# Four-layer kernel on eight cores: the context is loaded and projected first, the tokens' keys and values use plain fp32, and the last layers' products stand in a new order

## Chip, cores and metric

One Trainium2 chip, all eight cores, each with its own four sequences of 64 tokens. There is no traffic between cores. The metric is the device time of the slowest core, in microseconds (us). Differences of under about 0.2% are within what this kernel's measurement can tell.

## What is computed

x is 32 sequences x 64 tokens x 256, a context of the same shape goes with it, and four layers are added to x in turn:

```
x = x + attn0(layernorm(x), ctx)     # 16 query heads of 128, 4 key/value heads; rms_norm and rope on
                                     # q and k, rms_norm alone on the context's keys; causal on own tokens,
                                     # context keys all visible; out @ wo
x = x + ffn0(layernorm(x))           # sum of 8 matrices 256x256, divided by sqrt(8), plus bias
x = x + attn1(layernorm(x), ctx, seg_id)   # latent attention, 16 heads; a key k is seen where
                                     # seg_id-8 <= k <= seg_id ("segment mask")
x = x + ffn1(layernorm(x))           # small causal attention @ A gives mod = 0.1*tanh(..);
                                     # gate = silu(h@Win.T + mod*(h@A) @ B), up = h@Wup.T,
                                     # (gate*up) @ Wdown.T, plus its own input (residual)
```

## The kernel before

A core has 256 tokens as two tiles of 128 (t = 0, 1), each tile two sequences. All work is in one program in which each engine has a list of calls in an order written out by hand (POOL from L426, ACT from L756, DVE from L1140, PE from L1674, SP's loads from L274). Engines wait for each other by counting semaphores only; each runs its own list strictly in order, so what is queued behind a waiting instruction waits too.

**Stage one (to about 53 us).** SP issues x, ctxT, wk_ctx, wk, the first column group of wq, wv_ctx, wv, the other three groups, wo, and small tables. ACT's queue issues `first` (identity, masks, rope tables) and three small norm weights (L513 to L516). The projections are twelve "chunks" (L63): context keys c, own keys s, four query groups q for each t. `project(j)` (L1279) makes a chunk of 128x512 in one of two PSUM banks `q_ps`. Where an operand is an fp32 activation, it is split in a rounded part (hi, type fp32r) and a rest (lo), and `matmul3` (L108) makes lo*hi + hi*lo + hi*hi in three fast passes; a chunk takes six. ACT rounds wk, wv and two groups of wq (L547 to L554), DVE rounds the other two (L953), and DVE takes the rests (L936, L950). For the context's products plain fp32 is used, each `pe.matmul` of it being two records in the trace. `values(n)` (L1301) makes the values.

After a chunk: ACT squares it (`square`, L560), DVE scales the mean (`mean_squares`, L940), POOL takes the power -1/2 (`chunk_rms`, L346), DVE multiplies (`chunk_norm`, L960), and for all but the context chunks DVE makes two rope products (`rope`, L971), which POOL adds (`rope_add`, L353). PE transposes (`transpose_chunk`, L1316), ACT copies (`transposed_out`, L580). A query group then goes through `scores0` (PE), `max0` (DVE), `exp0` (ACT), `invert0` (DVE), `normalize` (POOL), `transpose_probs` (PE), `probs_out` (ACT), `attend0` and `project_out0` (PE). The keys of layer 2 (`keys2`, `keys2_out` L639, `rope_keys2` on DVE L1025 and on POOL L387, `transpose_keys2`) and folded weights (`fold_queries`, `fold_values`) lie between. `segment_mask` (L1032), seven small DVE instructions that need only loaded data, stands behind `chunk_norm(4)`. `scores0(u)` needs the same PSUM bank as `exp0(u-1)`, so it waits for it.

**Last layer (from about 142 us).** It has four score blocks (w = 0..3, `scores3`, `attend3` L1593, `transpose_probs(12..15)`), two of each t. The normed input of t = 1 comes late: `add_out(1)`, `norm_stats`, `norm_x`, `rms_rows` on DVE, then PE's `transpose_x(3, 1)`, then `x_high(3, 1)` on ACT, `queries_keys3(1)` on PE. The gated product has four half rows m (m = 0, 1 of t = 0): `up(m)`, `gate(m)`, `modulate(m)`, six passes each for up and gate. `up(0)` and `up(1)` share one bank, so `up(1)` waits for `up_out(0)` (ACT). The order is in part:

```
            up(0)
            transpose_probs(13)
            transpose_x(3, 1)
            up(1)
            queries_keys3(1)
            ...
            scores3(3)
            gate(0)
            transpose_probs(14)
```

`wb_high` (ACT, L732) and `wb_low` (DVE, L1104) split the matrix B that `modulate` uses.

Of the kernel before, what the change touches and what calls it, by code (L numbers as in the profile page):

```python
# [21 lines left out]
P = 128  # L22
# [10 lines left out]
G = 4  # L33
# [29 lines left out]
CHUNKS = [("c", 0, 0), ("s", 0, 0), ("q", 0, 0), ("q", 0, 1), ("q", 0, 2), ("c", 1, 0), ("s", 1, 0),  # L63
# [11 lines left out]
SEMAPHORES = """ctx_in x_in tables_in ident_in vc_in ks_in vs_in wq_in0 wq_in1 wq_in2 wq_in3 wo_in0 wo_in1 wo_in2  # L75
wo_in3 fac_in0 fac_in1 late_in wqr_in mla_q_in mla_v_in seg_in mod_in wb_in wg_in wd_in stored
halves_done masks_done tables_done kshi_done vshi_done kslo_done vslo_done wqhi_done wqhi2_done wqlo_done
# [38 lines left out]
def program(nc, dram):  # L116
    with ExitStack() as ctx:
# [20 lines left out]
        wks_hi, wvs_hi = kv_arena("wks_hi", 2048, [P, CK, QW], F32R), kv_arena("wvs_hi", 4096, [P, CK, QW], F32R)  # L138
        wks_lo, wvs_lo = kv_arena("wks_lo", 3072, [P, CK, QW], F32R), kv_arena("wvs_lo", 5120, [P, CK, QW], F32R)
        wks_raw, wvs_raw = kv_arena("wks_raw", 3072, [P, CK, QW]), kv_arena("wvs_raw", 5120, [P, CK, QW])  # L140
# [45 lines left out]
        first = sb("first", [P, 2 * P + SEQ + 2 * HD])  # L186
        ident, raw_mask = columns(first, 0, [P]), columns(first, P, [P + SEQ])
        cos_t, sin_t = columns(first, 2 * P + SEQ, [HD]), columns(first, 2 * P + SEQ + HD, [HD])
# [15 lines left out]
        bad = xT_f[:].rearrange("p c t n -> p (c t n)")[:, 0:2 * TT * SEQ].rearrange("p (a t k) -> p a t k", a=2, t=TT)  # L204
# [48 lines left out]
        up_banks, gate_banks = [q_ps[0], q_ps[0], qT_ps[:], n_ps[:]], [q_ps[0], q_ps[1], q_ps[0], q_ps[1]]  # L253
# [16 lines left out]
        def _(sp):  # L270
# [13 lines left out]
            weights(wvc[:], "wv_ctx", s["vc_in"])  # L284
            weights(wvs_raw[:], "wv", s["vs_in"])
# [40 lines left out]
        def _(pool):  # L326
            pool.memset(vdiag[:], 0.0).then_inc(s["tables_done"], 1)

            def rms_tables():

                pool.wait_ge(s["ident_in"], 16)
                pool.wait_ge(s["tables_in"], 3 * 16)
# [98 lines left out]
            rope_add(1)  # L431
# [7 lines left out]
            chunk_rms(6)  # L439
            rope_keys2()  # L440
            chunk_rms(7)
# [70 lines left out]
        def _(act):  # L512
            act.dma_start(first[:], dram["first"]).then_inc(s["ident_in"], 16)  # L513
            act.dma_start(norm_w[:, 0], dram["q_norm_w"].partition_broadcast(P)).then_inc(s["tables_in"], 16)
            act.dma_start(norm_w[:, 1], dram["k_norm_w"].partition_broadcast(P)).then_inc(s["tables_in"], 16)
            act.dma_start(kw_d[:], dram["k_norm_w"].rearrange("(p a) -> p a", a=1)).then_inc(s["tables_in"], 16)  # L516
# [5 lines left out]
            def x_high(layer, t):  # L522
# [3 lines left out]
                if layer == 0:  # L526
                    act.activation(xT_hi[:, :, t], src, ACT.Copy).then_inc(of("xhi_done", t), 1)
                    return
# [1374 lines left out]
```

## Time and profile before

| | |
|---|---|
| time, median of 3 runs | 186.67 us (186.61 to 186.79) |
| the profiled execution's own time | 186.26 us |
| its span (first to last instruction, slowest core) | 184.4 us |
| spans of the eight cores | 180.1 to 184.4 us |
| busy in the span: PE, DVE, ACT, POOL | 157.2, 103.0, 98.6, 91.1 us |
| mean granted TensorE clock, slowest core | 0.981 |

Busy time of PE is that of matmuls, which are pipelined: the duration of one runs past the start of the next. So the cost of a run of matmuls is the distance between starts, not the sum of durations. In a timeline a row gives the start, the duration of the group, engine, line, operation, what it writes and reads, the count, and in brackets the idle time of the engine before it and what ended it.

### The profile page before, as it was taken

Reading aid. Unit: us, or ns where it says so; the run is one execution under the profiler, and the core shown is the slowest. Engines: PE = TensorE matmul, PEld = TensorE weight load, DVE = VectorE, ACT = ScalarE, POOL = GpSimd, SP = SyncE. Lnnn points to the kernel's source line nnn. Section 1 sums busy time; section 2 is a strip of 40 time slices with the busy share of each in tenths; the row PEclk is TensorE's granted clock in tenths of the full one; section 3 lists DMA queues with packets and bytes.
Section 4 is the critical chain, followed back from the end, with each engine's and each line's share of the span. In section 5 each row is a group of like instructions: output and inputs, shape, how many; then the busy total and the mean of one; then the engine's idle time right before and its main releaser. Section 6 shows DMA issues by size and latency. Waiting matters only on the chain. (4 is left out here: it accounts for less than half of the span.)

```text
span 184.4 us, 3262 instructions; the slowest of 8 cores (180.1 to 184.4 us)
## 1 busy us (share of the span) xinstructions
PE 157.2 (85%) x1090; PEld 121.4 (66%) x1090; DVE 103.0 (56%) x230; ACT 98.6 (53%) x307; POOL 91.1 (49%) x96
## 2 busy tenths in 40 slices
PE   0075989888899999999989977998999589999993
PEld 0031556476787976999779655777777378777793
DVE  0432487999678664533415675367543820548761
ACT  2014677589778588566327564445846335324430
POOL 1206405666964979796409997367243730042000
PEclk9999999999999999999999999999999957999999
DMA  4879999407993321289671000000000000000001
GB/s 101 181 220 290 219 344 305 107 2 238 309 297 127 119 59 41 73 201 298 244 221 52 2 0 0 4 2 4 0 0 4 0 0 0 4 0 0 0 26 36
DMA packets 10896, 19.03 MB, mean 103 GB/s; under 512 B 1200, under 2 KB 7664, under 8 KB 10496
## 3 DMA queue, kind: packets, MB, share of 16 engines
q1 hardware_dynamic: 10304, 18.39, 33.8%
q10 hardware_dynamic: 576, 0.43, 1.7%
q8 instruction: 9, 0.15, 0.3%
q14 instruction: 7, 0.06, 0.1%
HBM read 18.56 MB, written 0.26 MB: 102 GB/s over the span
## 5 line engine op out<-in xcount | busy, mean ns | idle before, releaser
L372 POOL TENSOR_TENSOR prob<-prob,s_inv 128x512 f32<-128x512 f32 x16 | 18.1, 1134 | 26.7 <-DVE s_inv L1012 24.5
L351 POOL TENSOR_TENSOR rs<-ms,minus_half 128x4 f32<-128x4 f32 x12 | 14.2, 1180 | 10.4 <-DVE ms L945 10.1
L359 POOL TENSOR_TENSOR qr<-qc,qs 128x512 f32<-128x512 f32 x10 | 12.7, 1272 | 6.6 <-DVE qs L979 6.6
L618 ACT ACTIVATE probT<-t_ps 128x512 f32<-128x512 f32 x16 | 9.5, 596 | 11.5 <-PE t_ps L1370 11.4
L1396 PE MATMUL out_ps<-wo,att 128*128 128x256 f32 x64 | 15.2, 381 | 0.0
L569 ACT ACTIVATE sq<-q_ps 128x128 f32<-128x128 f32 x48 | 12.7, 288 | 4.8 <-PE q_ps L113 4.5
L1396 PEld LDWEIGHTS out_ps<-wo,att 128*128 128x128 f32 x64 | 11.5, 190 | 1.6 <-issue 0.4
L605 ACT ACTIVATE prob<-s_ps,s_bias 128x128 f32<-128x128 f32 x32 | 11.3, 375 | 2.1 <-DVE s_bias L987 2.0
L1370 PE MATMUL t_ps<-first,prob 128*128 128x128 f32 x64 | 9.9, 277 | 1.7 <-POOL prob L372 1.7
L396 POOL TENSOR_TENSOR qf<-qc,qs 128x256 f32<-128x256 f32 x8 | 6.0, 753 | 10.8 <-DVE qs L1070 10.8
L977 DVE TENSOR_TENSOR qc<-qn,cos_w 128x512 f32<-128x512 f32 x10 | 9.3, 926 | 2.8 <-POOL qr L359 2.8
L569 ACT ACTIVATION_READ_ACCUMULATOR sq<-q_ps 128x1 f32 x48 | 10.5, 220 | 0.0
L1343 PE MATMUL n_ps<-first,xn 128*128 128x128 f32 x10 | 2.3, 313 | 9.6 <-DVE xn L922 9.6
L415 POOL TENSOR_TENSOR wg_lo<-wg_raw,wg_hi 128x512 fp32r<-128x512 f32 x8 | 10.2, 1278 | 0.0
L379 POOL TENSOR_TENSOR fsum<-fsum,fac 128x512 f32<-128x512 f32 x7 | 8.9, 1272 | 2.5 <-DMA fac<-in_factors 2.5
L1370 PEld LDWEIGHTS t_ps<-first,prob 128*128 128x128 f32 x64 | 7.4, 140 | 3.7 <-POOL prob L372 2.3
L968 DVE TENSOR_TENSOR qn<-q_ps,rs 128x512 f32<-128x512 f32 x12 | 8.2, 685 | 2.5 <-POOL rs L351 1.5
L612 ACT ACTIVATE prob<-sq 128x512 f32<-128x512 f32 x8 | 5.0, 630 | 8.4 <-DVE sq L1004 8.3
L344 POOL TENSOR_TENSOR rstd<-var,minus_half 128x1 f32<-128x1 f32 x8 | 4.6, 571 | 9.4 <-DVE var L918 9.4
L111 PE MATMUL q_ps<-wq_hi,xT_lo 128*128 128x512 f32 x16 | 7.4, 462 | 1.8 <-DVE qn L968 0.9
L1010 DVE TENSOR_REDUCE s_sum<-prob 128x8 f32<-128x512 f32 x8 | 5.5, 685 | 6.0 <-ACT prob L612 6.0
L1001 DVE TENSOR_REDUCE s_max<-s_ps 128x8 f32<-128x512 f32 x8 | 5.5, 689 | 5.7 <-PE s_ps L1589 4.2
(244 smaller groups left out, 451.2 us busy)
## 6 DMA issues: line engine op xcount, KB each, us to landing
mla_v<-in_mla_v SPq DMA_DIRECT2D x1, 2560.0 KB, 16.9
wq_raw<-in_wq SPq DMA_DIRECT2D x4, 512.0 KB, 16.9
wo<-in_wo SPq DMA_DIRECT2D x4, 512.0 KB, 13.9
fac<-in_factors SPq DMA_DIRECT2D x7, 256.0 KB, 2.8
mla_q<-in_mla_q SPq DMA_DIRECT2D x1, 1280.0 KB, 7.5
mod_w<-in_mod_w SPq DMA_DIRECT2D x1, 1024.0 KB, 6.6
wg_raw<-in_w_upT SPq DMA_DIRECT2D x1, 1024.0 KB, 10.7
wg_raw<-in_w_inT SPq DMA_DIRECT2D x1, 1024.0 KB, 12.7
```

Source lines behind the costliest of these rows:

```text
L351: pool.tensor_tensor(rs[:, j % 2], ms[:, j % 2], minus_half[:, 0:G], ALU.pow).then_inc(s["rs_done"], 1)
L359: pool.tensor_tensor(qr[:, n % 2], qc[:], qs[:], ALU.add).then_inc(s["radd_done"], 1)
L372: pool.tensor_tensor(p, p, along(s_inv[:, v % 2, 0:blocks], 2, 512 // blocks), ALU.mult).then_inc(s["pn_done"], 1)
L379: pool.tensor_tensor(fsum[:], fsum[:], fac[:, r % 2], ALU.add).then_inc(s["fadd_done"], 1)
L415: pool.tensor_tensor(wg_lo[:, row, cols], wg_raw[:, row, cols], wg_hi[:, row, cols].bitcast(F32), ALU.subtract).then_inc(s["wglo_done"], 1)
L569: last = act.activation(sq[:, g], q_ps[j % 2][:, g * HD:(g + 1) * HD], ACT.Square, accum_out=ss[:, j % 2, g:g + 1])
L605: last = act.activation(prob[:, b, k * P:(k + 1) * P], s_ps[:, k * P:(k + 1) * P], ACT.Exp, bias=s_bias[:, b, k:k + 1], accum_out=s_sum[:, ...
L618: act.activation(probT[:, v % 2], t_ps[:], ACT.Copy).then_inc(s["pt_done"], 1)
L968: dve.tensor_tensor(qn[:, j % 2], q_ps[j % 2].rearrange("p (g d) -> p g d", g=G), along(rs[:, j % 2], 2, HD), ALU.mult).then_inc(s["qn_don ...
L977: dve.tensor_tensor(qc[:], qn[:, j % 2], along(cos_w[:, k], 1, G), ALU.mult)
L1370: last = pe.transpose(t_ps[:, k * P:(k + 1) * P], prob[:, v % 2, k * P:(k + 1) * P], ident[:])
L1396: last = pe.matmul(out_ps[:, t * D:(t + 1) * D], att0[:, u % 2, h], wo[:, g * HPG + h], start=g == 0 and h == 0, stop=g == G - 1 and h == ...
```

## The change

1. **Loads.** ctxT goes first on SP, wk_ctx in two halves with a semaphore each, then wv_ctx, wk, wq group 0, `first` (now with the norm weights in it), wv, the rest. x and the identity go on ACT's queue. One load of 361 KB takes the place of four.
2. **Start of PE.** Sixteen matmuls 128x256 on a zeroed tile (`warm_array`), then both context key chunks (`project_context`), then the transposes of x.
3. **Own keys and values in plain fp32**, with x copied as fp32 too (`x_high`); no rounding of wk and wv. All four groups of wq are rounded by DVE (`query_high`), none by ACT. Chunks are renumbered, chunk 2 gets bank `n_ps`.
4. **Order in stage one.** `masks` on DVE goes behind `x_low` and waits for the later `first`; `keys2_out` on ACT goes behind `exp0(0)`; on PE `fold_queries(0)` goes behind `transpose_probs(0)`; `segment_mask` goes from behind `chunk_norm(4)` to between `rope(11)` and `max0(5)`, and its scratch tile leaves xT_f.
5. **Last layer.** `up(1)` gets its own bank; `up(1)` and `gate(0)` go ahead of `transpose_x(3, 1)`. `wb_high` and `wb_low` go behind the work of t = 1. `attend3` writes its two sequences to PSUM partitions 0 and 32 and alternates between them; `tanh` becomes two instructions.

```
-CHUNKS = [("c", 0, 0), ("s", 0, 0), ("q", 0, 0), ("q", 0, 1), ("q", 0, 2), ("c", 1, 0), ("s", 1, 0),
+CHUNKS = [("c", 0, 0), ("c", 1, 0), ("s", 0, 0), ("q", 0, 0), ("q", 0, 1), ("q", 0, 2), ("s", 1, 0),
...
+            def warm_array():
+                pe.wait_ge(s["halves_done"], 1)
+                for _ in range(16):
+                    pe.matmul(n_ps[:, 0:TOK], modT[:, 0:P], modT[:], start=True, stop=True, skip_group_check=True)
+            def project_context():
+                pe.wait_ge(s["ctx_in"], 16)
+                for c in range(CK):
+                    pe.wait_ge(s[f"kc_in{c}"], 16)
+                    for t in range(TT):
+                        last = pe.matmul(q_ps[t], cT[:, c, t * P:(t + 1) * P], wkc[:, c], start=c == 0, stop=c == CK - 1)
...
-                        hi, lo = wks_hi, wks_lo
+                        last = pe.matmul(chunk_bank(j), xT_f[:, c, t], wks[:, c], start=c == 0, stop=c == CK - 1)
...
             rope(11)
+            segment_mask()
             max0(5)
...
-                for q in range(SPT):
-                    for k in range(PAIRS):
-                        last = pe.matmul(o_ps[0:RA, t * P + q * SEQ:t * P + (q + 1) * SEQ], ...
+                for k in range(PAIRS):
+                    for q in range(SPT):
+                        last = pe.matmul(o_ps[32 * q:32 * q + RA, t * P + q * SEQ:t * P + (q + 1) * SEQ], ...
...
             up(0)
+            up(1)
             transpose_probs(13)
+            gate(0)
             transpose_x(3, 1)
-            up(1)
             queries_keys3(1)
...
             scores3(3)
-            gate(0)
             transpose_probs(14)
...
             probs_out(12)
-            wb_high()
             exp1(13)
             up_out(0)
             probs_out(13)
             down_high(2)
+            up_out(1)
             x_high(3, 1)
-            up_out(1)
             down_high(3)
             queries3(1)
             ha_out(1)
+            wb_high()
             u_out(1)
...
             invert1(13)
-            wb_low()
             add_out(1, "out_ready", 12)
...
             keys3(1)
+            wb_low()
             modulation(0)
```

The orders of stage one after the change, up to the ninth chunk (behind that, but for `segment_mask`, they are as before):

```
ACT, stage one (new order)
    x_high(0, 0), x_high(0, 1), square(0), square(1), values_out(0), square(2), values_out(1),
    square(3), transposed_out(0), transposed_out(1), square(4), values_out(2), transposed_out(2),
    values_out(3), square(5), transposed_out(3), key_weights, square(6), rope_query_weights,
    transposed_out(4), square(7), exp0(0), keys2_out, square(8), transposed_out(5), keys2T_out
DVE, stage one (new order)
    x_low(0, 0), x_low(0, 1), masks, query_high(0), query_low(0), mean_squares(0), mean_squares(1),
    query_high(1), chunk_norm(0), query_low(1), chunk_norm(1), mean_squares(2), query_high(2),
    chunk_norm(2), rope(2), query_low(2), mean_squares(3), chunk_norm(3), mean_squares(4), rope(3),
    chunk_norm(4), query_high(3), mean_squares(5), rope(4), query_low(3), chunk_norm(5),
    mean_squares(6), rope(5), max0(0), chunk_norm(6), rope_query_weights, mean_squares(7),
    rope_keys2, rope(6), invert0(0), chunk_norm(7)
PE, stage one (new order)
    warm_array, project_context, transpose_x(0, 0), transpose_x(0, 1), values(0), values(1),
    project(2), project(3), transpose_chunk(0), values(2), transpose_chunk(1), project(4), values(3),
    transpose_chunk(2), project(5), fold_key_weights, transpose_chunk(3), project(6), scores0(0),
    keys2, transpose_chunk(4), project(7), project(8), transpose_chunk(5), scores0(1),
    transpose_keys2, transpose_probs(0), fold_queries(0), project(9)
```

## Rows read from the trace of the kernel before

**Rows 1.** Busy time by stretch: length, then each engine, PE clock, DMA share, GB/s
```profile
24.00:40.00 16.00, 13.19 (x57) 8.85 (x56) 14.34 (x28) 11.74 (x44) 7.98 (x6) 1.00 0.65 197
53.00:86.00 33.00, 32.84 (x219) 27.27 (x218) 18.76 (x38) 23.65 (x98) 25.96 (x24) 1.00 0.46 134
142.10:171.30 29.20, 25.93 (x216) 20.60 (x216) 15.28 (x32) 11.29 (x27) 8.47 (x8) 0.88 0.00 1
148.30:151.00 2.70, 2.70 (x8) 2.22 (x9) 0.61 (x2) 0.90 (x3) 0.96 (x1) 0.50 0.00 0
151.00:157.00 6.00, 6.00 (x42) 5.16 (x40) 0.42 (x1) 3.45 (x10) 0.00 (x0) 0.74 0.00 0
```

**Rows 2.** Timeline of ACT, two roundings that wait for their load
```profile
17.62 1.06 ACT L520 ACTIVATE wq_hi<-wq_raw 128x1024 fp32r<-128x1024 f32 x1 [1.54 <-DMA wq_raw<-in_wq]
...
24.54 1.06 ACT L520 ACTIVATE wq_hi<-wq_raw 128x1024 fp32r<-128x1024 f32 x1 [0.92 <-DMA wq_raw<-in_wq]
```

**Rows 3.** Timeline of PE in stage one
```profile
22.48 1.88 PE L1308 MATMUL o_ps<-wvc,cT 128*128 128x512 f32 x4
...
49.58 1.49 PE L1429 MATMUL n_ps<-mla_q 128*96 128x64 f32 x16
51.01 0.66 PE L1370 MATMUL t_ps<-first,prob 128*128 128x128 f32 x4
51.42 0.48 PE L111 MATMUL q_ps<-wq_hi,xT_lo 128*128 128x512 f32 x1
...
52.91 1.03 PE L1382 MATMUL o_ps<-probT,vals 128*128 128x256 f32 x4
```

**Rows 4.** Groups by line and shape: busy us, mean ns, idle before and releaser
```profile
L351 POOL TENSOR_TENSOR rs<-ms,minus_half 128x4 f32<-128x4 f32 x12 | 14.2, 1180 | 10.4 <-DVE ms L945 10.1
L359 POOL TENSOR_TENSOR qr<-qc,qs 128x512 f32<-128x512 f32 x10 | 12.7, 1272 | 6.6 <-DVE qs L979 6.6
...
L968 DVE TENSOR_TENSOR qn<-q_ps,rs 128x512 f32<-128x512 f32 x12 | 8.2, 685 | 2.5 <-POOL rs L351 1.5 <-PE qT_ps L1329 1.0
...
L938 DVE TENSOR_TENSOR wq_lo<-wq_raw,wq_hi 128x1024 fp32r<-128x1024 f32 x4 | 5.3, 1334 | 1.4 <-ACT wq_hi L520 1.3
```

**Rows 5.** Timeline of DVE in stage one
```profile
29.44 1.28 DVE L955 CAST wq_hi<-wq_raw 128x1024 fp32r<-128x1024 f32 x2
...
32.49 0.69 DVE L977 TENSOR_TENSOR qc<-qn,cos_w 128x512 f32<-128x512 f32 x1
33.10 0.42 DVE L978 TENSOR_TENSOR qs<-qn,sin_w 128x256 f32<-128x256 f32 x1
...
52.17 0.68 DVE L987 TENSOR_REDUCE s_bias<-s_ps 128x4 f32<-128x512 f32 x1
```

**Rows 6.** Timeline around the segment mask, and at its new place: DVE, POOL, PE
```profile
38.56 0.63 DVE L1035 CAST seg<-seg_i 128x2 f32<-128x2 int32 x1
...
40.20 0.29 DVE L1042 TENSOR_TENSOR seg_mask<-xT_f 128x128 bf16<-128x128 f32 x1
...
75.59 0.69 DVE L987 TENSOR_REDUCE s_bias<-s_ps 128x4 f32<-128x512 f32 x1
...
75.62 1.27 POOL L359 TENSOR_TENSOR qr<-qc,qs 128x512 f32<-128x512 f32 x1 [1.30 <-DVE qs L979]
...
78.06 0.18 DVE L995 RECIPROCAL s_inv<-s_sum 128x4 f32<-128x4 f32 x1 [1.77 <-ACT prob L605]
...
78.42 1.05 PE L1357 MATMUL s_ps<-keysT,qT 128*128 128x128 f32 x8
```

**Rows 7.** Timeline of the last layer, and one row of layer 2's scores: ACT, DVE, PE
```profile
103.52 1.15 PE L1516 MATMUL s_ps<-keysT,q2T 128*64 128x64 f32 x32
...
142.09 1.07 PE L1603 MATMUL o_ps<-probT,u_pairs 128*16 128x64 f32 x16
...
143.56 1.22 DVE L1107 TENSOR_TENSOR wb<-wb,wb 16x1024 fp32r<-16x1024 f32 x1
...
148.28 0.66 PE L1343 MATMUL n_ps<-first,cT 128*128 128x128 f32 x2 [1.88 <-DVE cT L1082]
```

More of the change, by code:

```diff
@@ L439, in _ @@
             chunk_rms(6)
+            rope_add(5)
+            chunk_rms(7)
             rope_keys2()
-            chunk_rms(7)
             rope_add(6)
@@ L568, in square @@
                 for g in range(G):
-                    last = act.activation(sq[:, g], q_ps[j % 2][:, g * HD:(g + 1) * HD], ACT.Square, accum_out=ss[:, j % 2, g:g + 1])
+                    last = act.activation(sq[:, g], chunk_bank(j)[:, g * HD:(g + 1) * HD], ACT.Square, accum_out=ss[:, j % 2, g:g + 1])
                 last.then_inc(s["sq_done"], 1)
@@ L1142, in _ @@
             norm_x(0, 0)
-            masks()
             norm_x(0, 1)
@@ L1146, in _ @@
             x_low(0, 1)
-            key_low()
+            masks()
+            query_high(0)
             query_low(0)
@@ L1150, in _ @@
             mean_squares(1)
+            query_high(1)
             chunk_norm(0)
-            value_low()
+            query_low(1)
             chunk_norm(1)
-            query_low(1)
-            rope(1)
             mean_squares(2)
             query_high(2)
-            query_high(3)
+            chunk_norm(2)
+            rope(2)
             query_low(2)
-            chunk_norm(2)
             mean_squares(3)
-            rope(2)
             chunk_norm(3)
-            query_low(3)
             mean_squares(4)
@@ L1167, in _ @@
             chunk_norm(4)
-            segment_mask()
+            query_high(3)
             mean_squares(5)
             rope(4)
+            query_low(3)
             chunk_norm(5)
             mean_squares(6)
+            rope(5)
             max0(0)
+            chunk_norm(6)
             rope_query_weights()
-            chunk_norm(6)
+            mean_squares(7)
             rope_keys2()
-            mean_squares(7)
             rope(6)
@@ L1309, in values @@
                 else:
-                    pe.wait_ge(of("xlo_done", t), 1)
-                    pe.wait_ge(s["vslo_done"], 1)
+                    pe.wait_ge(of("xhi_done", t), 1)
+                    pe.wait_ge(s["vs_in"], 16)
                     for c in range(CK):
-                        last = matmul3(pe, out, (xT_hi[:, c, t], xT_lo[:, c, t]), (wvs_hi[:, c], wvs_lo[:, c]), c == 0, c == CK - 1)
+                        last = pe.matmul(out, xT_f[:, c, t], wvs[:, c], start=c == 0, stop=c == CK - 1)
                 last.then_inc(s["v_ready"], 1)
@@ L1600, in attend3 @@
                 pT = probT[:, v % 2].rearrange("p (g n) -> p g n", g=PAIRS)
-                for q in range(SPT):
-                    for k in range(PAIRS):
-                        last = pe.matmul(o_ps[0:RA, t * P + q * SEQ:t * P + (q + 1) * SEQ], u_pairs[:, SPT * t + q, PAIRS * half + k],
-                                         pT[:, k, q * SEQ:(q + 1) * SEQ], start=half == 0 and q == 0 and k == 0,
-                                         stop=half == 1 and k == PAIRS - 1, skip_group_check=True)
+                for k in range(PAIRS):
+                    for q in range(SPT):
+                        last = pe.matmul(o_ps[32 * q:32 * q + RA, t * P + q * SEQ:t * P + (q + 1) * SEQ],
+                                         u_pairs[:, SPT * t + q, PAIRS * half + k], pT[:, k, q * SEQ:(q + 1) * SEQ],
+                                         start=half == 0 and k == 0, stop=half == 1 and k == PAIRS - 1, skip_group_check=True)
                 last.then_inc(s["pv_ready"], 1)
@@ L1672, in down @@
                 last.then_inc(s["down_ready"], 1)
+            warm_array()
+            project_context()
             transpose_x(0, 0)
             transpose_x(0, 1)
-            project(0)
-            project(1)
             values(0)
@@ L1879, in layout @@
                 same_head=c["same_head"], small=np.concatenate([norms, c["quarter"]], 1))
-    a.update(first=np.concatenate([c["ident"], c["masks"], c["cos_t"], c["sin_t"]], 1),
+    nw = [np.asarray(inputs[f"L0_xattn_{n}_norm_w"]) for n in ("q", "k")]
+    a.update(ident=c["ident"],
+             first=np.concatenate([c["masks"], c["cos_t"], c["sin_t"]] + [np.tile(w, (P, 1)) for w in nw] + [nw[1][:, None]], 1),
              late=np.concatenate([late[n] for n in LATE], 1),
```

138 lines of the change are left out of this document (61 added, 77 removed).

## The prediction

> **What bounds the kernel now.** First the busy time by stretch. From 53 to 86 us PE is busy 32.84 of 33.00 us [rows 1]: there it sets the time, and what comes late to it there is not made up. In front of that it isn't PE: from 24 to 40 us it lacks 2.8 of 16 us while DVE is busy 14.34 [rows 1]. The last layer (142.1 to 171.3) is the second weak stretch: PE is busy 25.93 of 29.20 us and its granted clock is 0.88 of full on average, 0.50 from 148.3 to 151.0 (1.2 GHz) and 0.74 in the next 6 us [rows 1], behind two idle pieces, the second 1.88 us before `transpose_x(3, 1)` [rows 7]. The timelines then say what each stretch waits for. So the change is costed in three places: what it does to PE's arrival at 53 us, what it inserts in 53 to 86, and what it takes from 142 to 171.
>
> **Head, until PE has made the ninth projection (project(9) ends at 52.91 [rows 3]).** The bytes in front of the second group of wq are nearly the same (4,009 KB by the shapes against 4,000), so it lands at 24.5 as now, the first at about 18.3, and `first`, with 2,985 KB up to it, at about 20 (between 2,464 KB at 17.62 and 4,000 KB at 24.54 [rows 2]).
>
> PE's own work: four products in plain fp32 take 1.88 us where six fast passes take 1.49 (51.42 to 52.91) [rows 3], 0.4 more in each of four products. That and the warm-up matmuls lie beside PE's idle time (it has nothing to do between `project(2)`, about 20.6, and `chunk_norm(0)`, about 25.8), so I cost them at nothing; without that cover they are 1.6 us. The context first gains nothing for the same reason: what waits is DVE.
>
> DVE: `masks` now waits for `first` until 20, then group 0 is rounded and split by 22.5, then `query_high(1)` waits for its load to 24.5, with `mean_squares` done and `chunk_norm(0)` queued behind it. From there to `max0(1)` the list holds 8 `chunk_norm` at 0.69 [rows 4], 6 `rope` at 1.35 (0.69 and twice 0.42, overlapping) [rows 5], 3 `query_low` at 1.33 [rows 4], 3 `query_high` at 0.64 (two took 1.28) [rows 5], `rope_query_weights` at 1.3 (nearly the size of a `query_low`), `max0` at 0.68, and small ones for 1.7: 5.5 + 8.1 + 4.0 + 1.9 + 1.3 + 0.7 + 1.7 = 23.2 us. On top come waits for POOL, which needs 1.18 and 1.27 for each chunk [rows 4]: walking the lists I get 0.9, 1.5, 0.6 and 0.7 for chunks 2 to 5 and 0.8 at `rope_keys2`, 4.5 together. So `max0(1)` starts at 52.2. Before it starts at 52.17 [rows 5]. What DVE is spared (the rests of wk and wv, the mask's 1.9 us) pays for the two roundings it takes over and the 5 us later start. **DVE comes out even.**
>
> PE's order does not. Before, `fold_queries(0)` (49.58 to 51.01, 1.43 us) fills PE while `prob(0)` is normalized [rows 3]. Now it stands behind `transpose_probs(0)`. `keys2_out` is behind `exp0(0)` on ACT, so DVE's and POOL's `rope_keys2` come later, and POOL's list has them ahead of `normalize(0)`: by the walk `prob(0)` is ready at about 51.6, 0.6 later. PE idles, then still has the fold to do: 1.43 + 0.6 = **2.0 us later** at project(9). The bounds of this term: -1.5 if POOL and DVE get through the head sooner than I walk (each of the 4.5 us of waits is a guess), +3.5 if `first` and group 1 land later by that much.
>
> **Middle: the segment mask.** At its old place it takes 38.56 to 40.49, 1.93 us [rows 6]. Its new place is between `rope(11)`, ending at 75.5, and `max0(5)`, which starts at 75.59 [rows 6]. `max0(5)` feeds `exp0(5)`, done at 78.06 (its `invert0` starts then), and `scores0(6)` starts on PE at 78.42 [rows 6]: 0.36 us of slack. PE is full there, so 1.93 - 0.36 = **1.5 us later**. Lower bound 0 (if DVE is ahead of PE by then); the upper one is in the second rival. Moving the mask out of stage one is in the even sum above.
>
> **Last layer.** Three terms.
> 1. Clock: 2.70 x 0.50 + 6.00 x 0.26 = 2.9 us are lost to the lower clock [rows 1]. `up(1)` and `gate(0)`, each six passes (1.4 us), need only t = 0 and fill the time until `transpose_x(3, 1)`. The chain to it gets shorter by `wb_low`, 1.22 us on DVE [rows 7], and about 0.95 of `wb_high` on ACT ahead of `exp1(13)`. PE reaches the transpose at about 147.8 without a pause, so the clock stays up: -2.9.
> 2. `attend3`: 16 passes in 1.07 us from one set of array columns [rows 7]. The scores of layer 2 alternate between two sets and do 32 passes of the same 64 columns in 1.15 [rows 7], so 16 take 0.57: 4 x 0.50 = -2.0. Bounds: 0 and -2.0.
> 3. Idle time: 3.3 us are there now (29.20 - 25.93 [rows 1]). They go, and new ones come: about 0.5 between `transpose_x(3, 1)` and the copy of its result, 0.4 at `up(2)`, since `wb_high` now stands ahead of `u_out(1)` on ACT, 1.1 at `transpose_probs(14)`, which has lost the cover of `gate(0)` and waits behind `wb_low` and `modulation(0)` on DVE, and 1.1 at the last two blocks. Sum 3.1, so -0.2. The second instruction of `tanh` costs 0.2 of ACT, which waits anyway: nothing.
>
> Together **-5.1 us**; bounds -2.5 (half the clock loss stays, `attend3` gains nothing) and -6.
>
> The Trainium skill (TensorEngine Tiling, Performance Considerations, Instruction Overhead) says that each matmul has an overhead of about 60 cycles and that a dimension already small gives no tiling factor; by it `attend3` with its 64 moving columns would gain nothing, and the sum would be 2.0 higher, 187.1. The rows of the scores speak for the gain.
>
> **Sum.** 2.0 + 1.5 - 5.1 = -1.6 us. The profiled execution took 186.26 us, so 184.7 for it; it lies 0.4 under the median of the runs, 186.67. I predict 186.67 - 1.6 = 185.1 us.
>
> **Rivals.**
> - *The head is not late* (25%). For it: DVE has 3 us less to do, and I guessed its waits. Against: `query_high(1)` can't start before 24.5. If `prob(0)` is there when PE asks, the fold costs nothing by its place: head 0 to -1.5. 186.67 - 0.8 + 1.5 - 5.1 = 182.3 us.
> - *The mask is cut up by POOL: slower than before* (20%). The cast of two columns at the head of the mask took 0.63 us, a reciprocal of four 0.18 [rows 6]: something held it, and the POOL instruction just ahead ended there. At the new place POOL has `rope_add(11)` from 75.62 [rows 6], `factor(5)`, `normalize(4)` and `factor(6)` back to back, four of about 1.27. If each of them gets between two of the seven small instructions, the mask takes 1.4 + 4 x 1.2 = 6.2 us instead of 1.9, and `scores0(6)` stands 5.8 us instead of 1.5; if two or three do, 3 to 4 more. Taking three: 185.1 + 3.6 = 188.7 us. It decides as soon as it adds more than 1.6. The Trainium skill (SBUF — State Buffer, Who interferes with whom) states that of a VectorE instruction that uses the shared port pair and a GpSimd instruction the one that starts first holds the pair and the other blocks fully; the 0.63 us agrees with it. Against: the four middle ones ran back to back at the old place.
> - *The last layer gives back less* (8%). If PE still pauses before the transpose and the clock falls, half the 5.1 goes: 187.7 us.
> - *Nothing comes of it* (2%): 186.7 us.
> - The forecast has 45%; its own range is 184.0 to 186.2.
>
> About 0.2% (0.4 us) is what the measurement can tell from no change. Faster by more: nearly all of the forecast and of the first rival, 0.45 x 0.95 + 0.24 = 0.67; slower: the mask, the last layer, 0.26; within: 0.07. The range that leaves out 2 in 10 goes from 181.5 (head -1.5 and small gains) to 188.6 (mask with nearly three cuts).
>
> **What would show it.** Head: `max0(1)` near 52, the ninth projection ending near 55 with PE idle ahead of `transpose_probs(0)`; if it ends before 53, the first rival. Middle: the distance from the first to the last of the mask's seven instructions, 1.9 or more than 4, and PE's wait ahead of `scores0(6)`. Last layer: granted clock 1.00 from 148 on, 16 passes of `attend3` in about 0.55, `transpose_act(1)` ending 24 us, not 29, behind the first `attend3`. If PE's clock dips anywhere else, as behind the new pause at 47 to 51, the sum is off by up to 2 us. The whole is wrong if stage one moves by more than 4 us either way.

## The result and the profile after

The changed kernel takes 190.51 us, median of four runs (189.37 to 191.59), beside 186.64 us for the kernel before in the same comparison (four runs, 186.12 to 186.79). The ratio is 1.021, 95% interval 1.014 to 1.028: **slower by 3.9 us**, where 185.1 us was forecast. The profiled execution took 190.08 us, its slowest core (core 6) spans 188.3 us. Some executions of every version are in a slower state, most of them with a lower granted clock on the cores of one die; medians here are over all executions, ratios leave those out.

To see where the time went, cut the span at three instructions of TensorE that stand in the same order in both kernels: the first `attend0`, the fifth, and the first `attend3`. The pieces are the head, the middle, what lies between, and the last layer (to the end of TensorE's last product). Medians over the eight cores of the profiled executions, in us:

| | head | middle | between | last layer |
|---|---|---|---|---|
| before | 52.1 | 29.8 | 60.07 | 38.4 |
| after | 54.4 | 34.9 | 60.07 | 34.1 |
| difference | +2.4 | +5.1 | 0 | -4.2 |
| forecast | +2.0 | +1.5 | 0 | -5.1 |

From the slowest core before (core 0) to the slowest after (core 6) it is +3.24, +5.81, -0.02 and -5.39, 3.64 together. So one term is far off, the middle.

Stretches of the kernel after (core 6, as all its rows below): length, then busy time of each engine, TensorE's granted clock, DMA share, GB/s.

```profile
40.00:53.00 13.00, 8.21 (x46) 6.64 (x46) 9.62 (x21) 6.86 (x33) 7.74 (x9) 0.84 0.98 340
53.00:62.00 9.00, 8.85 (x59) 7.74 (x57) 4.97 (x10) 6.12 (x29) 5.07 (x5) 0.86 0.09 32
62.00:86.00 24.00, 19.91 (x127) 15.59 (x128) 16.09 (x28) 14.06 (x54) 16.47 (x15) 1.00 0.27 79
86.00:100.00 14.00, 14.00 (x77) 12.50 (x77) 4.79 (x14) 7.22 (x25) 6.41 (x8) 0.88 0.46 187
...
145.00:160.00 15.00, 14.21 (x117) 11.11 (x116) 6.47 (x16) 7.62 (x16) 6.44 (x7) 1.00 0.00 1
```

The stretch that was full before [rows 1] now lacks 4.1 us between 62 and 86, and behind it the granted clock is 0.88. In the last layer the clock is 1.00, as forecast. **The middle**, VectorE's timeline (with `max0(5)` as the last row):

```profile
78.04 0.16 DVE L1020 CAST seg<-seg_i 128x2 f32<-128x2 int32 x1
78.23 1.26 DVE L1021 TENSOR_SCALAR seg_lo<-seg 128x2 f32<-128x2 f32 x1
79.52 1.22 DVE L1024 TENSOR_SCALAR bad<-late,seg 128x64 f32<-128x64 f32 x1
80.66 1.08 DVE L1025 TENSOR_SCALAR bad<-late,seg_lo 128x64 f32<-128x64 f32 x1
81.66 1.30 DVE L1024 TENSOR_SCALAR bad<-late,seg 128x64 f32<-128x64 f32 x1
82.88 0.24 DVE L1025 TENSOR_SCALAR bad<-late,seg_lo 128x64 f32<-128x64 f32 x1
83.16 0.29 DVE L1027 TENSOR_TENSOR seg_mask<-bad 128x128 bf16<-128x128 f32 x1
83.37 0.68 DVE L972 TENSOR_REDUCE s_bias<-s_ps 128x4 f32<-128x512 f32 x1
```

and GpSimd's over the same time:

```profile
78.20 1.27 POOL L361 TENSOR_TENSOR qr<-qc,qs 128x512 f32<-128x512 f32 x1 [1.30 <-DVE qs L964]
79.42 1.27 POOL L381 TENSOR_TENSOR fsum<-fsum,fac 128x512 f32<-128x512 f32 x1
80.64 1.04 POOL L374 TENSOR_TENSOR prob<-prob,s_inv 128x512 f32<-128x512 f32 x1
81.64 1.26 POOL L381 TENSOR_TENSOR fsum<-fsum,fac 128x512 f32<-128x512 f32 x1
```

Read them in pairs: each of four small instructions ends 0.02 to 0.06 us behind one of GpSimd's (79.49 and 79.47, 80.74 and 80.69, 81.74 and 81.68, 82.96 and 82.90). An instruction of 0.17 to 0.25 us lasts 1.1 to 1.3, on every one of the eight cores. The mask takes 5.4 us instead of 1.93 [rows 6], and `max0(5)` behind it starts at 83.37. TensorE then:

```profile
85.73 1.54 PE L1354 MATMUL s_ps<-keysT,qT 128*128 128x128 f32 x8 [4.09 <-ACT prob L597]
...
87.28 1.06 PE L1367 MATMUL t_ps<-ident,prob 128*128 128x128 f32 x4
```

It waits 4.09 us, and then `scores0(6)` takes 1.54 instead of 1.05 us [rows 6] and the transposes 1.06 instead of 0.60: the granted clock falls to half at about 86.4 and is full again from 89.8. The pause is 4.1 us; the low clock makes the other 1.7 of the 5.8 (14 us at a mean of 0.88 above lose 1.7).

**The head**, TensorE's timeline after:

```profile
47.66 0.41 PE L1416 MATMUL n_ps<-ident,kv 128*128 128x128 f32 x2 [1.40 <-POOL kv L391]
50.53 1.11 PE L1367 MATMUL t_ps<-ident,prob 128*128 128x128 f32 x4 [2.46 <-POOL prob L374]
51.44 2.71 PE L1426 MATMUL n_ps<-mla_q 128*96 128x64 f32 x16
53.91 0.77 PE L111 MATMUL q_ps<-wq_hi,xT_lo 128*128 128x512 f32 x1
...
56.15 1.02 PE L1379 MATMUL o_ps<-probT,vals 128*128 128x256 f32 x4
```

Against [rows 3]: two pauses, 1.40 and 2.46 us, and behind them the transposes, the fold (2.71 against 1.49) and most of the projection at half clock. `max0(1)` started at 51.69, 0.5 us earlier than before on its slowest core.

The head differs between cores by up to 4 us, in both kernels, with the landing of the loads. A measure without that: from VectorE's first `wq_lo` to the first `attend0` it is 33.4 us before (median, 32.5 to 34.8) and 36.8 after (36.1 to 37.2). Below this is called **the head's length**.

**The last layer**, TensorE's timeline after, beside [rows 7]:

```profile
151.12 0.63 PE L1602 MATMUL o_ps<-probT,u_pairs 128*16 128x64 f32 x16
...
156.41 0.38 PE L1340 MATMUL n_ps<-ident,cT 128*128 128x128 f32 x2
157.26 2.05 PE L1552 MATMUL q_ps<-xT_f,wqk_s 128*128 128x128 f32 x16 [0.47 <-ACT xT_f L538]
...
174.07 0.66 PE L1654 MATMUL q_ps<-ident,act_f 128*128 128x128 f32 x4
```

No pause ahead of `transpose_x(3, 1)` (156.41), 16 passes of `attend3` in 0.63 us instead of 1.07, and `transpose_act(1)` ends 23.6 us behind the first `attend3`.

### The profile page after: what moved, and what is told of

It is laid out like the page before. It is cut to its first block and busy times, and to the rows that moved or that the text cites. A ratio compares the mean times of both kernels' runs of the same rounds, so it can differ in the third digit from the quotient of the medians.

```text
span 188.3 us, 3275 instructions; the slowest of 8 cores (184.2 to 188.3 us)
## 1 busy us (share of the span) xinstructions
PE 160.7 (85%) x1098; PEld 123.7 (66%) x1098; DVE 106.4 (57%) x230; ACT 95.7 (51%) x307; POOL 90.8 (48%) x96
## 5 line engine op out<-in xcount | busy, mean ns | idle before, releaser
L374 POOL TENSOR_TENSOR prob<-prob,s_inv 128x512 f32<-128x512 f32 x16 | 17.1, 1068 | 31.6 <-DVE s_inv L997 19.6
L361 POOL TENSOR_TENSOR qr<-qc,qs 128x512 f32<-128x512 f32 x10 | 13.5, 1352 | 3.8 <-DVE qs L964 3.8
L561 ACT ACTIVATE sq<-q_ps 128x128 f32<-128x128 f32 x44 | 11.6, 282 | 5.9 <-PE q_ps L113 5.2
L1367 PE MATMUL t_ps<-ident,prob 128*128 128x128 f32 x64 | 10.8, 296 | 4.3 <-POOL prob L374 4.3
L1354 PE MATMUL s_ps<-keysT,qT 128*128 128x128 f32 x64 | 9.0, 286 | 4.1 <-ACT prob L597 4.1
L1367 PEld LDWEIGHTS t_ps<-ident,prob 128*128 128x128 f32 x64 | 8.1, 151 | 6.3 <-POOL prob L374 5.0
L1354 PEld LDWEIGHTS s_ps<-keysT,qT 128*128 128x128 f32 x64 | 8.3, 197 | 5.3 <-issue 4.9
L561 ACT ACTIVATION_READ_ACCUMULATOR sq<-q_ps 128x1 f32 x44 | 9.3, 211 | 0.0
L953 DVE TENSOR_TENSOR qn<-q_ps,rs 128x512 f32<-128x512 f32 x11 | 7.5, 682 | 3.0 <-POOL rs L353 3.0
L1379 PE MATMUL o_ps<-probT,vals 128*128 128x256 f32 x32 | 8.4, 385 | 0.0
```

Source lines behind the costliest of these rows:

```text
L361: pool.tensor_tensor(qr[:, n % 2], qc[:], qs[:], ALU.add).then_inc(s["radd_done"], 1)
L374: pool.tensor_tensor(p, p, along(s_inv[:, v % 2, 0:blocks], 2, 512 // blocks), ALU.mult).then_inc(s["pn_done"], 1)
L561: last = act.activation(sq[:, g], chunk_bank(j)[:, g * HD:(g + 1) * HD], ACT.Square, accum_out=ss[:, j % 2, g:g + 1])
L1354: pe.matmul(s_ps[:, k * P:(k + 1) * P], qT[:, b, q, 2 * h:2 * h + 2].rearrange("p h t -> p (h t)"), keysT[:, SPT * t + q, g], start=k == 0 ...
L1367: last = pe.transpose(t_ps[:, k * P:(k + 1) * P], prob[:, v % 2, k * P:(k + 1) * P], ident[:])
```

## The experiments

Every version computes all that the kernel before computes. Times are medians; pieces are medians over the eight cores of the profiled execution, as in the table above. The pieces tell more than the times, since the head alone moves a run by 1 to 2 us from one execution to the next.

### The segment mask: four runs

**mask_quiet**, the mask where VectorE has slack and GpSimd little to do:

```diff
 rope(11)
-segment_mask()
 max0(5)
 invert0(5)
 max0(6)
+segment_mask()
```

> The changed kernel, but segment_mask stands behind max0(6), where VectorE has 3 us without work and GpSimd, behind factor(7), none. Theory A (GpSimd's instructions cut the mask up, and the pause of TensorE that this makes also halves its clock): from project(9) to attend0(4) the changed kernel took 34.92 us against 29.11 before; these 5.8 go, the seven instructions take 1.9 to 3 us, and the time is 190.5 - 5.8 = 184.7 us, ratio 0.990 to the kernel before. Rival B (the mask costs 1.5 as forecast, and the rest of the 5.8 comes from the state in which the head leaves TensorE, clock and lateness): 190.5 - 1.5 = 189.0 us, ratio 1.013.

Measured: 185.44 us, ratio 0.991 (0.986 to 0.996). The middle is 28.9 us instead of 34.9, on every core without TensorE's wait. VectorE's first and last of the seven (core 6):

```profile
84.49 0.64 DVE L1020 CAST seg<-seg_i 128x2 f32<-128x2 int32 x1
...
86.15 0.29 DVE L1027 TENSOR_TENSOR seg_mask<-bad 128x128 bf16<-128x128 f32 x1
```

1.95 us. Theory A holds, B falls: the place of the mask was worth all of the middle's loss. On five of the eight cores the piece between is 60.75 instead of 60.07. The traces of just these five show a smaller case of the same thing: one of the small instructions is again as long as a `factor` of GpSimd that runs beside it (core 1; 0.17 us on core 6), and TensorE then waits 0.5 us ahead of `transpose_x` for VectorE's `xn`, the normed input. On the other three cores that `factor` waited longer for its load (1.44 us on core 3) and stretched none of them.

```profile
81.26 1.19 DVE L1021 TENSOR_SCALAR seg_lo<-seg 128x2 f32<-128x2 f32 x1
```

**mask_back**, the mask behind `chunk_norm(4)` again, its old place:

> The changed kernel, but segment_mask stands behind chunk_norm(4) again, in the first stage as before. Theory A: the 5.8 us of the middle go; in the first stage the mask costs between 0 (project(9) waits for GpSimd's normalize(0), and VectorE has slack towards it) and 1.9 us (VectorE sets the head, as I wrote): 184.7 to 186.6 us, ratio 0.990 to 1.000. The difference to mask_quiet is the price of the mask in the first stage. Rival B: 189.0 to 190.9.

Measured: 186.70 us, ratio 0.9995 (0.996 to 1.004). Middle 28.9, between 60.07, head's length 37.2 (36.8 to 40.0) against 36.4 in mask_quiet. So VectorE has less slack in the first stage than the mask is long: it costs 0.9 us there in the median. Three cores lie 2.4 to 3.6 us above the median of mask_quiet, more than the 1.9 us of the mask; why is not shown. The loss of the middle goes here too.

**adds_moved**, the mask as changed, two of GpSimd's four instructions beside it moved behind `normalize(5)`:

```diff
 rope_add(11)
-factor(5)
 normalize(4, 4)
-factor(6)
 normalize(5, 4)
+factor(5)
+factor(6)
```

> The changed kernel with the mask where it is, but factor(5) and factor(6) of GpSimd stand behind normalize(5), so that beside the mask GpSimd has only rope_add(11) and normalize(4), two instructions in place of four. If GpSimd's instructions are what stretches the mask, each by one of them: 5.4 - 2 x 1.2 = 3.0 us from first to last, the pause of TensorE ahead of scores0(6) falls from 4.1 to 1.7 us, and with a part of the clock loss the time is 190.5 - 2.4 to 190.5 - 4 = 186.5 to 188.1 us. Rival (VectorE's own waits between dependent small instructions make it long at this place): mask 5.4 us and 190.5 us as before.

VectorE and TensorE of its core 1:

```profile
77.09 1.26 DVE L1021 TENSOR_SCALAR seg_lo<-seg 128x2 f32<-128x2 f32 x1
78.39 0.99 DVE L1024 TENSOR_SCALAR bad<-late,seg 128x64 f32<-128x64 f32 x1
79.29 0.24 DVE L1025 TENSOR_SCALAR bad<-late,seg_lo 128x64 f32<-128x64 f32 x1
...
79.89 0.29 DVE L1027 TENSOR_TENSOR seg_mask<-bad 128x128 bf16<-128x128 f32 x1
```

```profile
82.47 1.63 PE L1354 MATMUL s_ps<-keysT,qT 128*128 128x128 f32 x8 [1.95 <-ACT prob L597]
```

Two of the small instructions are long, not four; the mask takes 3.3 us (3.0 expected) and the pause is 1.95 to 1.98 on all eight cores (1.7 expected). That is the direct test of the mechanism: the mask gets shorter by about one GpSimd instruction for each that is taken away, and VectorE's own waits are not it. The time stayed at 190.57 us (ratio 1.023, 1.015 to 1.032), a miss: the middle fell to 31.2 us, but the piece between grew to 61.1 us (median, up to 63.5). GpSimd now comes late to what is queued behind its `factor` calls, the last of which waits for its load; the power -1/2 that VectorE needs for `xn` is among it, and TensorE waits for `xn` ahead of `transpose_x` on seven cores, 0.6 to 3.2 us. GpSimd and TensorE of core 2:

```profile
89.14 1.26 POOL L381 TENSOR_TENSOR fsum<-fsum,fac 128x512 f32<-128x512 f32 x1 [3.87 <-DMA fac<-in_factors]
...
92.51 0.41 PE L1340 MATMUL n_ps<-ident,xn 128*128 128x128 f32 x2 [3.21 <-DVE xn L913]
```

A part of the gain was given back one stage later. (The profiled execution took 187.95 us, 2.1 less than that of the changed kernel, so the pieces show a gain that the median of the runs does not.)

**mask_alone**, the kernel before with only the mask moved:

> The kernel before, with one edit of the change alone: segment_mask taken from behind chunk_norm(4) and put behind rope(11). Theory A: the middle is 5.8 us longer, the head at most 1.9 shorter: 190.6 to 192.4 us, ratio 1.021 to 1.031. My forecast of this term, 1.5 us: 186.2 to 188.1 us, ratio 0.998 to 1.008.

The middle is 36.1 us against 29.8, with the same wait of 4.07 to 4.58 us on all eight cores; the profiled execution spans 190.9 us against 184.4 before. That execution took 192.67 us; the other three took 201.7 to 201.9, and no ratio came out of the four. In the one that can be compared, the mask's move loses 6 us without any other part of the change, above even the 192.4 of theory A.

### The head: five runs, all but one on top of mask_quiet

**fold_first**, TensorE's old order:

```diff
-transpose_probs(0)
 fold_queries(0)
+transpose_probs(0)
```

> The run mask_quiet (185.4 us) with one more edit: on TensorE fold_queries(0) stands ahead of transpose_probs(0) again. In the changed kernel the first attend0 begins 38.5 us behind the mask's first cast on each core, and 4.4 us behind max0(1), against 0.7 before. Theory (the fold has lost the wait that hid it, and runs at half clock behind the pause): it runs in the pause, 1.4 to 2.7 us, and what is behind runs at the full clock: first attend0 3 us earlier, 182.4 us, ratio 0.977. Rival (prob(0) itself is what is late, and the low clock only passes to the next instructions): 1.0 to 1.5 us, 184 to 184.4.

Measured: 182.97 us, ratio 0.977 (0.970 to 0.983). The head's length falls from 36.4 to 34.3 us: 2.0 us, between the two expectations. The fold now starts in the pause, but the low clock had not gone: on four cores the fold itself takes 2.2 to 2.8 us (2.67 on core 2), on the other four it runs at full clock (1.54 us on core 3) and the clock falls behind it, at the transposes (1.12 there).

**prob_first**, TensorE's order as changed, but `prob(0)` earlier:

```diff
 # VectorE
+invert0(0)
 rope_keys2()
 rope(6)
-invert0(0)
 # GpSimd
+normalize(0, 4)
 rope_keys2()
 rope_add(6)
-normalize(0, 4)
```

> mask_quiet with other edits, TensorE's order left as in the changed kernel: invert0(0) stands ahead of rope_keys2 on VectorE, and normalize(0) ahead of rope_keys2 and rope_add(6) on GpSimd. exp0(0) is done at 44.7, VectorE is without work until 46.05 and GpSimd until 46.68, so prob(0) is normalized by 46.3 instead of 50.5. If its lateness is the cause of the pause ahead of transpose_probs(0), TensorE goes there by 48.1, fold and project(9) follow at full clock, and the first attend0 comes up to 4 us earlier: 181.4 us, ratio 0.972. If something else comes last there (kv normalized later by 1.0 on GpSimd, max0(1)), it is 1 to 2 us: 184 us.

Measured: 181.42 us, ratio 0.967 (0.959 to 0.975). Head's length 31.4 us, 4.9 less than mask_quiet. TensorE (core 2):

```profile
45.63 0.41 PE L1416 MATMUL n_ps<-ident,kv 128*128 128x128 f32 x2 [1.40 <-POOL kv L391]
45.88 0.60 PE L1367 MATMUL t_ps<-ident,prob 128*128 128x128 f32 x4
46.61 1.54 PE L1426 MATMUL n_ps<-mla_q 128*96 128x64 f32 x16
```

The second pause is gone, and with it the low clock, on all eight cores (1.00 from 43 to 52 us). The middle gives 1.1 us back (30.1 against 28.9). This version beats both kernels, with the fold still at its new place.

**keys_out_first**, `keys2_out` ahead of `exp0(0)` on ScalarE:

> mask_quiet with keys2_out ahead of exp0(0) on ScalarE, as it was before the change relative to it. VectorE waited 1.82 us for it, with rope_keys2, rope(6) and normalize(0) behind it. If this place makes prob(0) late: keys2_out is done 1.3 us earlier, normalize(0) starts at 48.1 instead of 49.4, and the first attend0 comes 1.4 us earlier, 184.0 us. If exp0(0), now 1.3 us later, takes it all back: no change, 185.4.

Measured: 184.27 us, ratio 0.978 (0.973 to 0.982); the median names none of the four runs, 182.28, 182.40, 186.15 and 186.69, and the ratio is that of the first two. The head's length has two values: 32.2 to 32.5 us on five cores, 35.6 to 36.0 on three. TensorE of core 0 and of core 1, the same piece of each:

```profile
46.70 0.66 PE L1367 MATMUL t_ps<-ident,prob 128*128 128x128 f32 x4 [1.38 <-POOL prob L374]
47.20 1.49 PE L1426 MATMUL n_ps<-mla_q 128*96 128x64 f32 x16
...
47.58 1.11 PE L1367 MATMUL t_ps<-ident,prob 128*128 128x128 f32 x4 [1.38 <-POOL prob L374]
48.49 2.71 PE L1426 MATMUL n_ps<-mla_q 128*96 128x64 f32 x16
```

and the granted clock (column behind the engines') from 48 to 52 us on core 0 and on core 1:

```profile
48.00:52.00 4.00, 4.00 (x30) 3.58 (x29) 2.23 (x5) 3.27 (x18) 3.28 (x3) 1.00 0.64 182
...
48.00:52.00 4.00, 4.00 (x23) 3.81 (x22) 1.56 (x6) 1.36 (x4) 2.25 (x2) 0.50 0.90 275
```

The two cores have the same instructions and the same waits (1.26 us ahead of `scores0(1)`, then 1.38), and differ here in the clock: 1.0 or 0.5 of full (2.4 or 1.2 GHz). From `transpose_probs(0)` to the first `attend0` it is 3.28 us on core 0 (46.70 to 49.98) and 6.09 on core 1 (47.58 to 53.67). That prices the low clock by itself, 2.8 us, twice the pause in front of it. This shows too that `keys2_out` behind `exp0(0)` was part of the lateness: TensorE's wait for `kv` (1.40) is gone and the one for `prob(0)` fell from 2.45 to 1.38, while a new one of 1.26 came ahead of `scores0(1)`, as `exp0(0)` is now later. On the five cores the head gained 4 us, on the three 0.4 to 0.7; 1.4 or nothing had been expected.

**fold_alone**, the kernel before with only the fold moved behind the transposes:

> The kernel before with one edit in the head: fold_queries(0) behind transpose_probs(0). My forecast costs the place of the fold at its own 1.43 us: 188.0 us, ratio 1.008. If the pause that it leaves also halves the clock for transpose, fold and part of project(9), as in the changed kernel (2.71 instead of 1.49 for the fold, 2.24 instead of 1.5 for the projection), 1.4 + 1.2 + 0.7 + 0.4 = 3.7 us: 190.3 us, ratio 1.020.

TensorE of core 6:

```profile
50.98 0.66 PE L1370 MATMUL t_ps<-first,prob 128*128 128x128 f32 x4 [1.26 <-POOL prob L372]
51.47 1.50 PE L1429 MATMUL n_ps<-mla_q 128*96 128x64 f32 x16
```

Measured: 187.42 us, ratio 1.003 (0.999 to 1.007). From `max0(1)` to the first `attend0` it takes 2.11 us instead of 0.73: the 1.4 us of the forecast, at full clock. The time itself does not tell this from no change. So the trace shows the step rightly priced for the kernel before; in the changed one the longer pauses add to it and the clock falls.

**keys_fold**, keys_out_first and fold_first together:

> keys_out_first with fold_queries(0) ahead of transpose_probs(0) as well. In keys_out_first five cores ran the pauses of 1.26 and 1.38 us at full clock (first attend0 32.3 us behind the first rounding rest of wq) and three fell to half (36). If the fold fills the second pause, all eight stay at full clock and the fold's time is hidden: 31 to 31.5 us on every core, spans of the three slow cores 4 us shorter, 181.0 us, ratio 0.970. If the first pause (1.26) alone lets the clock fall, some cores still take 34 to 36 and the time is that of keys_out_first, 183 to 184.

TensorE of core 4:

```profile
47.35 1.54 PE L1426 MATMUL n_ps<-mla_q 128*96 128x64 f32 x16 [0.57 <-ACT keysT L646]
48.73 0.61 PE L1367 MATMUL t_ps<-ident,prob 128*128 128x128 f32 x4
```

Measured: 181.19 us, ratio 0.964 (0.955 to 0.974), the same as prob_first within the intervals. The head's length is 31.0 to 32.5 us on all eight cores: with the fold in the second pause (0.57 us of it are left), no core loses the clock there. On five of them the last layer takes 35.4 instead of 34.1 us; on core 4, the slowest, the granted clock dips there to 0.7 in one slice of the page. Part of the gain is given back so. Neither the first pause of 1.26 us (1.58 on core 4) nor the 0.57 was enough here to let the clock fall.

### The last layer: five runs

**tail_alone**, the kernel before with the last layer's edits alone:

> The kernel before with the edits of its last layer alone (attend3 and tanh, places of up(1), gate(0), wb_low, wb_high, x_high(3, 1)). From the first attend3 to TensorE's end it should take 34.1 us as in the changed kernel, against 38.4 on most cores before; head and middle as before. If the gain is the last layer's own: 186.6 - 4.3 = 182.3 us, ratio 0.977 (my forecast was 5.1, 181.5). If part of it came from the state in which the changed head and middle leave the queues, it is less.

Measured: 182.89 us, ratio 0.979 (0.972 to 0.986). Last layer 34.15 us, head 52.5 and middle 29.5: the gain is the last layer's own, 4.2 us.

**attend3_old**, mask_quiet with the old loops of `attend3` and one tanh for each t in place of two (the text below counts four, of both t):

```diff
-for k in range(PAIRS):
-    for q in range(SPT):
-        last = pe.matmul(o_ps[32 * q:32 * q + RA, ...
+for q in range(SPT):
+    for k in range(PAIRS):
+        last = pe.matmul(o_ps[0:RA, ...
```

> mask_quiet with the old order of attend3 (all products into the same 16 columns, query blocks outside, pairs inside) and one tanh in place of four. From the rows: 4 x (1.07 - 0.63) = 1.8 us longer from the first attend3 to the end (34.13 becomes 35.9), 187.2 us. Rival (the page's rule, no gain from tiling of small products): no difference, 185.4 us; third case: some of the four lie beside another wait: 0.9 us.

Measured: 185.35 us, ratio 0.995 (0.992 to 0.998), beside 0.991 for mask_quiet, with overlapping intervals. The last layer is 35.12 us, 0.98 more on seven cores (on core 0 of mask_quiet it was 35.3 already). The third case: the new order saves 0.44 us four times, 1.76, but 0.47 of it comes back as a longer wait ahead of `transpose_probs(14)` (0.92 us in mask_quiet, 0.45 here); the remaining 0.3 was not traced.

**gates_back** (`up(1)` and `gate(0)` at their old places) and **wb_back** (`wb_low` and `wb_high` at theirs):

> mask_quiet with up(1) behind transpose_x(3, 1) and gate(0) behind scores3(3) again; the new places of wb_low and wb_high are kept. From the first attend3 to the end it took 38.4 us before on most cores and 34.13 after; 1.8 of the 4.3 are attend3. Theory (the two blocks fill the pause, and keep the clock up): the other 2.5 come back, 187.9 us. Rival (the gain is from wb_low and wb_high, which stood in the chain to transpose_x(3, 1)): less than 1 us, below 186.4.

> mask_quiet with wb_low and wb_high at their old places; up(1) and gate(0) keep their new ones. attend3 gave 1.0 of the last layer's 4.3 us and the two blocks of products 0.6 when each was undone by itself; 2.7 are left. If they belong to the shorter chain to transpose_x(3, 1) (1.22 us of VectorE and 0.95 of ScalarE): from the first attend3 to the end 36.8 us instead of 34.13, 188.1 us. If either edit is enough to keep TensorE busy (its products now cover the chain): less than 1 us, 35.1 at most, 186.4 us.

Measured: 184.42 us (ratio 0.985, 0.979 to 0.991) and 185.47 us (0.994, 0.990 to 0.998); last layer 34.71 and 34.96 us, 0.6 and 0.8 more than 34.13. Both expectations of a large return missed, and in both runs the small case held; the times do not tell either from mask_quiet (0.991), only the pieces do. In gates_back part of the 0.6 is another edit's: ScalarE's `up_out(1)` keeps its new place ahead of `x_high(3, 1)`, and with `up(1)` behind the transpose, `x_high(3, 1)` now waits for `up(1)`. TensorE so waits 0.96 us ahead of `queries_keys3(1)` instead of 0.47. TensorE ahead of `transpose_x(3, 1)` waits 1.17 us in the one and 0.49 in the other, and the granted clock stays 1.00 (core 3 of gates_back, core 1 of wb_back):

```profile
148.57 0.41 PE L1340 MATMUL n_ps<-ident,cT 128*128 128x128 f32 x2 [1.17 <-DVE cT L1067]
```

```profile
153.21 0.41 PE L1340 MATMUL n_ps<-ident,cT 128*128 128x128 f32 x2 [0.49 <-DVE cT L1067]
```

**both_back**, the two together. Not only `attend3` is kept new, also `up(1)`'s own bank and `up_out(1)` ahead of `x_high(3, 1)`:

> mask_quiet with all of the last layer's order undone (up(1), gate(0), wb_low, wb_high at their old places) and only attend3 kept new. Undone one at a time they cost 0.6 and 0.8 us from the first attend3 to TensorE's end (34.71 and 34.96 against 34.13). If they only add, this takes 35.5 us, 186.9 us in all. If either is enough to keep the clock up and only without both it falls, as on most cores of the kernel before, it takes 38.4 - 1.0 (attend3) = 37.4 us where the clock falls and 36.8 - 1.0 = 35.8 where it stays, 187.5 to 188.7 us.

TensorE, then ScalarE, of core 1:

```profile
148.96 0.65 PE L1367 MATMUL t_ps<-ident,prob 128*128 128x128 f32 x4 [1.44 <-POOL prob L374]
151.51 0.41 PE L1340 MATMUL n_ps<-ident,cT 128*128 128x128 f32 x2 [1.89 <-DVE cT L1067]
155.34 3.66 PE L1552 MATMUL q_ps<-xT_f,wqk_s 128*128 128x128 f32 x16 [0.96 <-ACT xT_f L538]
```

```profile
154.42 0.60 ACT L735 ACTIVATE up_sb<-q_ps 128x512 f32<-128x512 f32 x1 [3.65 <-PE q_ps L113]
154.91 0.38 ACT L538 ACTIVATE xT_f<-n_ps 128x256 f32<-128x256 f32 x1
```

Measured: 190.82 us, ratio 1.017 (1.009 to 1.025); last layer 38.35 us (38.2 to 40.6), more than in either case of the expectation. It is not a sum: 0.6 and 0.8 apart, 4.2 together. Only with both edits undone do the pauses of 1.44 and 1.89 us come together; behind them `up(1)` runs at half clock, and on three cores (1, 2, 6) so does `wqk_s`, 3.7 us instead of 2.05. That 38.35 is the 38.4 of before does not mean that `attend3`'s new order is worth nothing here: the 0.96 us ahead of `wqk_s` comes from the kept place of `up_out(1)`, and the kernel before has no wait there. What `attend3` is worth inside such a stretch stays open.

## Why the prediction was wrong, point by point

- **Middle, the wrong step.** "1.93 - 0.36 = 1.5 us later" carried the mask's length over from a place where GpSimd let it run to one where it doesn't. The second rival named the mechanism, its four instructions and its price of 5.8 us; measured 5.8 (5.1 by medians), and adds_moved shows the cause: what failed is the premise that seven small instructions take 1.93 us wherever they stand, and they took 5.4. It had 20%, and its 188.7 us took three cuts, 3.6 us on top of the 1.5, where all four came. The argument against it was that the middle instructions "ran back to back at the old place"; they did, because no GpSimd instruction was due there (it was idle from 39.16 to 40.65 us). At the new place its list held four in a row, and the rows showed that. The forecast should have gone by the rival's 6.2 us. That its 5.8 came out to the tenth is luck: it is 4.1 us of pause and 1.7 of low clock, where the rival took 6.2 - 0.36 for the pause alone and nothing for the clock.
- **Head, right in sign, near in size partly by luck.** +2.0 forecast, +2.4 by medians (+3.4 by the head's length, which leaves out how the loads landed). Of its parts the fold's 1.43 us is confirmed by fold_alone (1.4), and `max0(1)` near 52 by 51.69. The "0.6 later" of `prob(0)` was too little: TensorE waits 1.40 and 2.46 us. And the half clock behind the pauses, which I had named as a doubt of up to 2 us and not put into the sum, costs 2.8 where it was measured by itself (keys_out_first). The claim that GpSimd's and VectorE's place for `prob(0)` was what made it late is shown by prob_first. My dates for the loads were wrong: `first` landed at 14 to 17 us instead of 20, and wq's second group by 20.4 us (core 6) instead of 24.5; what VectorE gained by that was lost in waits for `keys2_out` (1.82 us on core 6) and the products. And a plain fp32 product costs 1.72 us from start to start (35.78 to 37.50 on core 6), 0.2 more than six passes, not the 0.4 that the duration of its group gave; in the sum this term stood at nothing.
- **Last layer, right in direction, its terms wrong in size.** -5.1 forecast, -4.2 by medians (-5.4 on the slowest cores); two terms were too large and one too small. Clock: 2.9 was taken from core 0, which is the one with the longest last layer (39.5); on most it is 38.4, and one core of the kernel before ran it at full clock in 36.8 (three cores did in fold_alone), so that the low clock costs 1.6 us there. `attend3`: 4 x 0.44 instead of 4 x 0.50, of which 1.0 us reaches the end. The third term, 0.2 in the forecast, took the rest: with these numbers filling the pauses is worth 36.8 - 1.0 - 34.1 = 1.7 us, a difference and not a measurement of its own.
- **Two rules beside the rows.** 16 passes into alternating columns took 0.63 us, into the same columns 1.07. The Trainium skill (TensorEngine Tiling, Performance Considerations, Instruction Overhead) advises against a tiling factor from a dimension that is already small. The prediction read from it that `attend3` gains nothing; the measurement decides against that reading. VectorE's small instructions ended with GpSimd's, four times 1.1 to 1.3 us instead of 0.17 to 0.25. With that agrees what the Trainium skill (SBUF — State Buffer, Who interferes with whom) states, that the engine that starts second on the shared port pair is blocked fully by the one that holds it.
- **Not settled:** which cores lose the clock behind the same pauses (in keys_out_first it is the three that came to the second pause latest from their own start, but that is one execution); what the new loads, the first matmuls on a zeroed tile, the context's place and plain fp32 are worth, since no run takes one of them back by itself; and how much of the gap between the head's +3.4 and the fold's 1.4 is pause and how much clock, since any edit that shortens the one also changes the other.

## What to carry to other kernels

Before a chain of small VectorE instructions is moved, lay GpSimd's list beside its new place: each may last as long as the GpSimd instruction beside it, so seven small ones of 1.9 us can take 5.4. A place with slack behind it and little on GpSimd takes that away almost wholly; in mask_quiet one GpSimd instruction still met the mask on five cores and cost 0.7 us. Where TensorE waits, count the low clock behind the pause too: here 1.7 us behind one of 4.1, and 2.8 behind one of 1.4 that followed one of 1.26. And look at several close pauses as one: in the last layer either of two edits that break their sequence brings nearly all of the gain, and the second little, so neither is worth by itself what undoing it alone shows.

## What was not expected of the hardware

The same instructions with the same waits of 1.26 and 1.38 us left TensorE at full clock on five cores and at half on three, with heads 3.6 us apart. In the kernel before the same two pauses of the last layer (0.98 and 1.89 us on core 6, 1.00 and 1.89 on core 1) gave 36.8 us on core 6, with a granted clock of 1.00 throughout, and 38.2 on core 1. The wait on core 6, and the stretch around it (the clock is 1.00):

```profile
148.03 0.41 PE L1343 MATMUL n_ps<-first,cT 128*128 128x128 f32 x2 [1.89 <-DVE cT L1082]
```

```profile
147.00:150.00 3.00, 1.98 (x11) 1.73 (x12) 1.45 (x3) 1.32 (x5) 2.02 (x2) 1.00 0.00 0
```

Since the time is that of the slowest core, a schedule with such pauses pays for the worst of eight draws.
